# Layer 0 attention: exponentials of the next pair ahead of the copies of this pair on ScalarE, and a later bias add on GpSimd

**Profile.** One profiled execution on the slowest core, in us unless ns is written; L12 is line 12 of the kernel. 1 busy time (PEld: TensorE's weight loads), 2 busy tenths in 40 slices (PEclk: granted clock), 3 DMA queues, 4 the chain that ended last, 5 costly groups with the idle time before them and its releaser, 6 DMA issues. The chain is left out here.

```text
span 2304.0 us, 45076 instructions
## 1 busy us (share of the span) xinstructions
PE 2171.8 (94%) x14656; PEld 1901.4 (83%) x14656; DVE 1531.6 (66%) x4834; ACT 1100.5 (48%) x2782; POOL 792.3 (34%) x620
## 2 busy tenths in 40 slices
PE   5799888998699999999999999999999998999998
PEld 4577666676599999999999999999999997788886
DVE  5466555665477777877777777777777886433336
ACT  4877666777144444444444444444445343223222
POOL 1544422441233443533434434434435333111011
PEclk7899998999799999999999999999999999999999
DMA  2110111101430000000100000000000000000001
GB/s 87 56 36 13 46 46 46 37 13 71 162 153 0 19 28 0 18 27 0 46 0 18 27 0 18 27 0 18 27 0 18 0 0 28 19 27 27 18 18 73
DMA packets 19847, 73.17 MB, mean 32 GB/s; under 512 B 2624, under 2 KB 3136, under 8 KB 17600
## 3 DMA queue, kind: packets, MB, share of 16 engines
q1 hardware_dynamic: 19776, 72.36, 8.8%
HBM read 55.57 MB, written 16.78 MB: 31 GB/s over the span
## 5 line engine op out<-in xcount | busy, mean ns | idle before, releaser
L1439 ACT ACTIVATE a_q_hi<-kept_rows 128x512 fp32r<-128x512 f32 x128 | 81.2, 634 | 403.4 <-POOL kept_rows L1241 401.2
L823 DVE CUSTOM_DVE_ANT_0 l_p<-l_bank,kept_mask 128x256 f32<-128x256 f32 (+1 forms) x512 | 151.9, 353 | 177.5 <-PE l_bank L312 95.0
L1426 ACT ACTIVATE kept_rows<-kept_rows,a_nmax 128x128 f32<-128x128 f32 (+1 forms) x512 | 226.9, 445 | 65.4 <-DVE a_nmax L1513 64.0
L24 PE MATMUL a_bank<-a_XT_hi,a_Wq_hi 128*128 (+1 forms) x896 | 253.6, 283 | 0.0
L25 PE MATMUL a_bank<-a_XT_lo,a_Wq_hi 128*128 (+1 forms) x896 | 253.6, 283 | 0.0
L26 PE MATMUL a_bank<-a_XT_hi,a_Wq_lo 128*128 (+1 forms) x896 | 253.6, 283 | 0.0
L1241 POOL TENSOR_TENSOR kept_rows<-kept_rows,a_tmp 128x512 f32<-128x512 f32 x127 | 164.4, 1294 | 191.8 <-DVE a_tmp L1533 191.8
L24 PE MATMUL a_bank<-a_Wo_hi,a_o_hi 128*128 128x512 f32 x512 | 205.5, 401 | 1.1 <-DVE a_o_lo L1491 1.1
L1639 POOL TENSOR_TENSOR a_k<-a_k,a_tmp 128x256 f32<-128x256 f32 x64 | 47.2, 738 | 452.5 <-DVE a_tmp L1533 452.5
L26 PE MATMUL a_bank<-a_Wo_hi,a_o_lo 128*128 128x512 f32 x512 | 199.8, 390 | 0.0
L25 PE MATMUL a_bank<-a_Wo_lo,a_o_hi 128*128 128x512 f32 x512 | 199.5, 390 | 0.0
(11 more groups left out here) (268 smaller groups left out, 6581.3 us busy)
## 6 DMA issues: line engine op xcount, KB each, us to landing
kept_stage<-w_attn SPq DMA_DIRECT2D x7, 1536.0 KB, 6.0
kept_stage<-w_attn SPq DMA_DIRECT2D x8, 1024.0 KB, 4.8
kept_raw<-w_ffn SPq DMA_DIRECT2D x8, 513.0 KB, 3.5
kept_rows<-xT SPq DMA_DIRECT2D x8, 512.0 KB, 5.4
l_X<-x SPq DMA_DIRECT2D x8, 512.0 KB, 3.9
x<-l_X SPq DMA_DIRECT2D x16, 256.0 KB, 2.0
x2T_hi<-kept_stage SPq DMA_DIRECT2D x8, 512.0 KB, 4.3
x2T_lo<-kept_stage SPq DMA_DIRECT2D x8, 512.0 KB, 5.1
```

The costliest lines, as they stand in the source:

```text
L24: pe.matmul(out, w[0], x[0], start=first, stop=False)
L823: dve.tensor_tensor_reduce(t, src, msk, -SCALE, BIG, ALU.add, ALU.min, nmax[:, st, j:j + 1]).then_inc(masked, 1)
L1426: act.activation(t, t, ACT.Exp, bias=nmax[:, j:j + 1], scale=-1.0, accum_out=rsum[:, j:j + 1]).then_inc(exp_done, 1)
```

**Starting point.**

| | before |
|---|---|
| median of the runs, us | 2305.97 |
| the profiled execution's own time, us | 2305.83 |
| its span, us | 2304.0 |
| granted TensorE clock, share of full speed | 0.973 |
| TensorE busy, 0 to 616 us | 514.38 |
| ScalarE busy, 0 to 616 us | 410.19 |
| VectorE busy, 0 to 616 us | 349.21 |
| GpSimd busy, 0 to 616 us | 220.86 |

**Reference program.**

```python
def _L0_attn_ref(x, Wq, Wk, Wv, Wo):
    ...
    scores = jnp.einsum('bqhd,bkhd->bhqk', xq, xk) / math.sqrt(HEAD_DIM)
    scores = jnp.where(causal[None, None], scores, -jnp.inf)
    probs = jax.nn.softmax(scores.astype(jnp.float32), axis=-1).astype(xq.dtype)
    out = jnp.einsum('bhqk,bkhd->bqhd', probs, xv).reshape(b, s, N_HEADS * HEAD_DIM)
    return out @ Wo
...
    base_out = jnp.einsum('bsd,od->bso', x, W_base) + b_base
...
    x = _layernorm(x + _L0_attn_ref(x, ...))
    x = _layernorm(x + _L0_ffn_ref(x, ...))
    x = _layernorm(x + _L1_attn_ref(x, ...))
    x = _layernorm(x + _L1_ffn_ref(x, ...))
```

**Patch.** In each turn ScalarE takes the exponentials of the next pair first, ahead of every copy of the turn; before, the copy of the transposed pair and some others stood ahead of them. GpSimd's bias add waits in addition until both tiles of X have been normalised (the first normalisation of the batch).

```diff
                 for i in range(NP):
+                    if i + 1 < NP:
+                        exponentials(b, i + 1)
+                    elif heads:
+                        exponentials(n, i + 1 - NP)
                     if i == 13:
                         if heads:
                             queries_turned(n, 0, 1)
@@
                     if i == 7:
                         if heads:
                             keys_turned(n, 0, 0)
-                    if i + 1 < NP:
-                        exponentials(b, i + 1)
-                    elif heads:
-                        exponentials(n, i + 1 - NP)
                     if i == 0:
                         if tails:
                             outputs_high(m, 0)
@@
             def add_bias(m, t):
 
                 wait(pool, x1_turned, 2 * m + 1 + t)
+                wait(pool, normed, 4 * m + 2)
                 pool.tensor_tensor(X[:, t], X[:, t], b_base[:], ALU.add).then_inc(b_added, 1)
```

**Outcome.** Change in run time: -0.83%.

The changed kernel takes 2286.36 us, the median of four runs (2284.40 to 2290.57); the kernel before, beside it, 2306.57 us. The ratio is 0.9917, with an interval of 0.9898 to 0.9935: about 20 us less. The forecast was 2294 us, in a range of 2281 to 2306. The profiled execution took 2290.57 us and its span is 2288.8 us.

What follows compares the result with a forecast made beforehand. TensorE was taken to bound layer 0, waiting for ScalarE in turns with little other work. The sum 18 - 5 + 5 - 6 = 12 us saved gave 2294 us, range 2281 to 2306.

Steps and rivals of the forecast that it cites:

- four terms of its sum: Layer 0: 18 us of waits saved, 5 us returned, 5 us saved by the bias add, 6 us charged at seams.
- the loop's seam: Branch of ScalarE's loop: TensorE would stand earlier with less left to do; charged 1.5 us at each of four, 6 us.
- the bias add: GpSimd's add behind VectorE's second normalisation (1.27 us, the first 0.54): about 0.7 us a batch saved, some 5 us in seven.
- the gap: After the branch's first copy ScalarE issues nothing for 4.46 us; with four exponentials ahead, that copy probably falls behind this.
- The turns: Layer 0, turns with little other work: TensorE's waits for ScalarE cost about 26 us, some 18 go, about 5 return.
- the copy and the masks: About 5 us return as waits for the transposed pair's copy, now behind 1.48 us of exponentials, or at the masks.
- The collision that the prediction saw: GpSimd's bias add runs while VectorE normalises the second tile: 1.27 us where the first took 0.54, and TensorE waits.

**Why the prediction was right, and where its sum was wrong.**

The prediction said 2294 us, 12 us less than before, and the kernel took 2286.36 us, 20 us less. Two of the four terms of its sum had the wrong sign, the loop's seam and the bias add, and the direction came out right through an effect that the prediction does not contain: the change made ScalarE's loop shorter. With the loop held at its old length the changed kernel took 2321.70 us, 16 us more than before. That the time lies near the forecast is luck.

**The main cause of the 20 us is a shorter loop on ScalarE.** Layer 0's middle batches are a hardware loop on ScalarE. Before the change its body is 262 instructions long, and at each of its three branches back (the seams; the prediction counted four) ScalarE issued nothing for 1.9 us and then, after one copy, for 4.1 to 4.7 us, while instructions were fetched. TensorE waited, and its granted clock fell to a mean of 0.77 over the 16 us around one such seam. After the change the body is 247 instructions long, and nothing is fetched there: 28 fetches in the whole execution on the queue that fetches them for 43, no idle, a clock of 1.00 in the 16 us around the same seam. With the loop written out in the kernel before, it took 2283.73 us for 2305.69, so the seams had cost some 22 us; beside that the changed kernel, with 2286.36 us, is no faster. With the changed kernel's loop padded to 262 instructions the fetches came back and it took 2321.70 us; padded to 255 it took 2288.66 us. The prediction charged 6 us here. Its step, that four exponentials put first would push the copy that TensorE waits for behind the gap, is sound: in the kernel padded to 262 the copy came behind both idles, and TensorE stood 9.59 us for it at one seam. The charge was too low even so: the seams cost 35 us in the new order (2321.70 for 2286.36) and 22 in the old. What failed is that it took the gap as given. The order changes how many instructions compute the values of waits, and with that the length of the body.

The Trainium skill, "Runtime: NRT & Kernel Launch", section "Instruction fetch mechanics", says that a taken branch to a target outside the instruction window makes the engine fetch it before it goes on. The trace agrees, with 4.46 us of idle at a seam and 15 more fetches. The same section speaks of a window of two pages of 256 instructions; by its length a body of 262 would fit in that, and it was fetched again, so here the measurement decides.

**The turns: the wait went as foreseen, both sizes were too small, and most of the gain was given back where the prediction did not look.** The prediction said that with the exponentials ahead of the copy the wait for them, 26 us, would lose 18, and that 5 would return at the copy and the masks. The wait fell from 27.1 to 1.8 us. With the seams and a collision at the routing (below) out of both kernels, the new order is worth 21 us (2258.29 for 2279.32). There 26.8 us of that wait go and 15.4 us return, 6.4 at the copy of the transposed pair and 9.0 at that of the weighed values: 11 us net where the prediction had 13, so its two errors of size nearly cancel. Another 8.1 us come from the second normalisation, which in the batches read starts 0.16 us ahead of the bias add in the new order and 0.28 us behind it in the old; the prediction had given that gain to the later bias add. With the collision at the routing in place the new order is worth 8 us (2275.38 us, new order with the old bias add; 2283.73, old order with the loop written out).

The missing step is a neighbour: with TensorE and ScalarE quicker through the turns, VectorE's routing (the choice of experts, a string of small operations) comes earlier against GpSimd's stacking of queries and the split of x behind it (long operations on 128x512 and 128x1024 elements). It starts 3.2 us after the stacking in each of six batches, where it was 3.5 to 5.1 us, and 3.0 us with the later bias add. It ran under the stacking before the change too; but the time by which its operations on 128x16 elements are held grew from 11 us in all to 22, with the later bias add to 27. One of them takes 2.25 us for 0.18, and TensorE waits 13.5 us in all for the routing where it waited 3.1, with the later bias add 17.5.

**The bias add: a gain of 5 us was forecast, and it cost 11.** The collision that the prediction saw is real: alone in the old order, the later bias add took VectorE's second normalisation to 0.54 us and TensorE's wait for it from 14.8 to 9.0 us. But the time fell only 2.3 us, to 2303.44, hardly clear of noise, since the later bias add delays GpSimd's stacking into the routing: TensorE's wait for the routing grew from 3.1 to 7.9 us. In the new order the wait for the normalisation is 6.6 us without the later add, so it has nothing to save, and the change with it is 11 us slower than without (2286.36 for 2275.38 us). With the stacking held until the routing is done, the difference is 1 us (2257.26 for 2258.29), so the 11 us come through the collision. Only 4 of them show as a longer wait for the routing (17.5 us for 13.5); in the profiled executions, which lie 15 us apart, an estimate from the mean granted clock of the span, 0.975 for 0.980, puts some 10 us there.

The terms together: 22 us from the seams and 21 us from the turns, less 13 us by which the collision grows in the new order (from 4.4 us, 2283.73 less 2279.32, to 17.1 us, 2275.38 less 2258.29), less 11 us that the bias add puts on top: 19 us. These are the steps from one measured kernel to the next, so they add up by their making; with the steps in another order the sizes would differ.

The Trainium skill, "SBUF — State Buffer", section "Who interferes with whom", says that VectorE and GpSimd share a port pair, that an operation of VectorE with two inputs in SBUF contends with GpSimd operations that read SBUF, and that the order of issue decides which of the two is blocked. The traces agree: two additions of the routing, which have two such inputs, ended within 0.04 us of the GpSimd operation that they had started under. A third operation of the routing, with one tensor as its input, was held in the same way. The ports themselves no trace shows.

What stays open: why a body of 255 instructions is not fetched again and one of 262 is. Lengths between them and other places of the loop were not tried.

**What to carry to other kernels.**

Before costing what a new order does at a loop's branch, compare the built loop's length and look for idle time with no releaser just behind the branch; here 15 instructions in one engine's loop were worth 35 us, more than the whole reordering. When a chain gets quicker, ask which two engines now meet that did not, or meet for longer: a string of small VectorE operations is better not run under long GpSimd operations, and here one wait that holds GpSimd back until they are done gave 29 us. Measure the halves of a change apart: here one of them was better alone, by 11 us. A time near the forecast does not show that the sum behind it holds.

**What the runs showed of the hardware that was not expected.**

A loop body of 262 instructions on ScalarE was fetched again at every branch back, with 1.9 and then 4.1 to 4.7 us of idle, and one of 255 was not; where a body of 247 started (15 places apart) made no difference. With the exponentials first behind the branch the two idles were 5.95 and 3.33 us. A VectorE operation of 0.18 us on 128x16 elements took up to 2.26 us under a GpSimd operation of 2.4 us, and ended with it. Which engine is held went by a start of tenths of a microsecond: a normalisation on 128x512 elements that started 0.28 us behind GpSimd's add took 1.27 us, and one that started 0.16 us ahead of it took 0.54 us, with the add at 1.52 us for 1.27.
